# Routed token rows turned by VectorE's 32x32 blocks instead of TensorE transposes

## The diff under test

In stage 1 a split row is laid out so that the four chunks (high and low half, two chunks of 128 features) alternate element by element, and a quarter of a row holds 32 features of each chunk. ScalarE, not VectorE, casts the high half; TensorE's transposes of stage 1 read every fourth element. In stage 3 four loads, two issued by SyncE and two by ScalarE, put the quarters of the rows on four groups of 32 partitions, 256 bytes for each row and quarter; one VectorE instruction transposes all 32x32 blocks of a tile into `x_t`. The tails are loaded by a DMA of their own, eight bytes a row. TensorE's transposes of stage 3 and the PSUM copies go.

```diff
+QUADS = 4
+QW = ROW // QUADS
+        x_quad = [t[:, :, :].rearrange("p a n -> p (a n)")[:, 0:SUB * ROW].rearrange("p (t n) -> p t n", n=QW)
+                  for t in x_split[0:2]]
+        def x_half(i, hl):
+            return x_split[i % 3][:, :, 0:ROW].rearrange("p a (f h c) -> p h a c f", h=2, c=DC)[:, hl]
+        def by_chunk(t):
+            return t[:, :, :].rearrange("p a (c f) -> p a c f", c=DC)
...
             def load_slots(j, par, half, first=False):
                 if not first:
-                    wait_ge(sp, s_tr2, j - 1)
-                    wait_ge(sp, s_tail, j - 1)
+                    wait_ge(sp, s_xt2, j - 1)
                 r = sp.value_load(tab_x[0:1, ds(j, 1)], min_val=0, max_val=SPARE)
-                if half:
-                    src, dst = rows(slots_x, r, P), x_split[par][:, 0:1, :]
-                else:
-                    src, dst = rows(slots_x, r, TILE), x_split[par][:, :, :]
-                sp.dma_start(dst, src).then_inc(s_xs_in[par], 16)
+                n = P if half else TILE
+                for qd in range(QUADS if first else QUADS // 2):
+                    src = slots_x[ds(r, n), qd * QW:(qd + 1) * QW].rearrange("(b t) f -> t b f", t=32)
+                    sp.dma_start(x_quad[par][qd * 32:(qd + 1) * 32, 0:n // 32, :], src).then_inc(s_xs_in[par], 16)
+
+            def load_tail(j, par, half, first=False):
+                if not first:
+                    wait_ge(sp, s_to, j - 1)
+                r = sp.value_load(tab_x[0:1, ds(j, 1)], min_val=0, max_val=SPARE)
+                subs = 1 if half else SUB
+                sp.dma_start(tail[par][:, 0:subs, :].bitcast(f16),
+                             slots_x[ds(r, subs * P), ROW:].rearrange("(a p) d -> p a d", p=P)).then_inc(s_tail[par], 16)
...
                 load_pj(j, par, first=isinstance(j, int) and j == 1)
+                load_tail(j, par, this, first=isinstance(j, int) and j == 1)
...
+            def split_x_hi(i):                       # ScalarE
+                par = i % 2
+                if i >= 3:
+                    act.wait_ge(s_scat[1 - par], 64 * ((i - 3) // 2 + 1))
+                    act.wait_ge(s_tr, i - 2)
+                act.wait_ge(s_xn, 2 * i + 2)
+                nc.scalar.copy(x_half(i, 0), by_chunk(xn[par])).then_inc(s_hl, 1)
+
+            def load_quads(j, par, half):            # ScalarE's queue
+                act.wait_ge(s_xt2, j - 1)
+                act.nop(nofuse=True)
+                r = act.value_load(tab_x[0:1, ds(j, 1)], min_val=0, max_val=SPARE)
+                n = P if half else TILE
+                for qd in range(QUADS // 2, QUADS):
+                    src = slots_x[ds(r, n), qd * QW:(qd + 1) * QW].rearrange("(b t) f -> t b f", t=32)
+                    act.dma_start(x_quad[par][qd * 32:(qd + 1) * 32, 0:n // 32, :], src).then_inc(s_xs_in[par], 16)
...
             for i in range(1, NA):
-                gelu(i, i % 2, b_s)
+                gelu(i, i % 2, b_s, banks=(0, 1))
+                split_x_hi(i + 1)
+                gelu(i, i % 2, b_s, banks=(2, 3))
...
-            def step2(j, par, half=False):
+            def step2(j, par, half=False, following=None):
+                if following is not None:
+                    load_quads(j + 2, par, following)
                 act.wait_ge(s_bfc_in[par], nth(j, par))
                 gelu(R0 + j, par, b_fc[par], n=P if half else TILE)
...
+                if u % 3 == 1 and NA + 1 + u // 3 < SHARED:
+                    split_x_hi(NA + 1 + u // 3)
...
-            def split_x_hi(i):                       # VectorE
-                par = i % 2
-                if i >= 3:
-                    dve.wait_ge(s_scat[1 - par], 64 * ((i - 3) // 2 + 1))
-                    dve.wait_ge(s_tr, i - 2)
-                wait_ge(dve, s_xn, 2 * i + 2)
-                ve.tensor_copy(x_split[i % 3][:, :, 0:D], xn[par][:, :, :]).then_inc(s_hl, 1)
-
             def split_x_lo(i):
                 par = i % 2
                 wait_ge(dve, s_hl, 2 * i + 1)
-                ve.tensor_tensor(x_split[i % 3][:, :, D:ROW], xn[par][:, :, :], x_split[i % 3][:, :, 0:D],
-                                 ALU.subtract).then_inc(s_hl, 1)
+                ve.tensor_tensor(x_half(i, 1), by_chunk(xn[par]), x_half(i, 0), ALU.subtract).then_inc(s_hl, 1)
...
-            def copy_slots(j, par, n=TILE):
-                dve.wait_ge(s_tr2, j + 1)
+            def turn_slots(j, par, n=TILE):
+                dve.wait_ge(s_xs_in[par], nth(j, par, 16 * QUADS))
                 if not (isinstance(j, int) and j < 2):
-                    dve.wait_ge(s_to, j - 1)
-                keep_tail(par, n // P)
-                dve.wait_ge(s_mm1, BANKS * (R0 + j - 1))
-                ve.tensor_copy(x_t[:, par, :, 0:n], tr16[:, :].rearrange("p (c n) -> p c n", n=TILE)[:, :, 0:n]
-                               ).then_inc(s_xt2, 1)
+                    dve.wait_ge(s_mm1, BANKS * (R0 + j - 1))
+                ve.transpose(x_t[:, par, :, 0:n].rearrange("p c (b t) -> p b c t", t=32),
+                             x_quad[par][:, 0:n // 32, :].rearrange("p b (r c) -> p b c r", r=32)).then_inc(s_xt2, 1)
...
                 if u == 29:
-                    copy_first(side16[u % 2])
+                    turn_slots(0, 0)
+                if u == 30:
+                    turn_slots(1, 1, n=P)
...
+            def transpose_quads(src, out=tr16):
+                for hl in range(2):
+                    for c in range(DC):
+                        for a in range(SUB):
+                            n = (hl * DC + c) * TILE + a * P
+                            chunk = src[:, a, 0:ROW].rearrange("p (f k) -> p k f", k=2 * DC)
+                            ins = nc.tensor.transpose(out[:, n:n + P],
+                                                      chunk[:, hl * DC + c, :], ident_h[:, :])
...
-            def body2(j, par, prev=False, this=False, following=False):
+            def body2(j, par, prev=False, this=False):
                 up2(j, par, this)
-                tr2(j + 1, 1 - par, following)
                 down2(j - 1, 1 - par, prev)
```

More of the change, by code:

```diff
@@ L267, in moe_attention_block @@
         s_table = sem("s_table")
-        s_tail = sem("s_tail")
+        s_tail = sem2("s_tail")
         s_to = sem("s_to")
@@ L546, in _, with body2 @@
             load_pj(0, 0, first=True)
+            load_tail(0, 0, False, first=True)
             load_slots(2, 0, is_half(2))
-            def body2(j, par, slots=None):
+            def body2(j, par, slots=None, this=False):
                 if j is not LAST:
@@ L555, in body2 @@
                 load_pj(j, par, first=isinstance(j, int) and j == 1)
+                load_tail(j, par, this, first=isinstance(j, int) and j == 1)
             LAST = ROUTED - 1
-            body2(1, 1, slots=(is_half(3),))
+            body2(1, 1, slots=(is_half(3),), this=True)
             body2(2, 0, slots=(is_half(4),))
             with pairs(sp, 3, MIXED - 3) as j:
-                body2(j, 1, slots=(True,))
+                body2(j, 1, slots=(True,), this=True)
                 body2(j + 1, 0, slots=(False,))
             for j in range(MIXED - 3, MIXED + 2):
-                body2(j, j % 2, slots=(is_half(j + 2),))
+                body2(j, j % 2, slots=(is_half(j + 2),), this=is_half(j))
             with pairs(sp, MIXED + 2, ROUTED - 2) as j:
@@ L754, in _ @@
             nc.scalar.mul(w_shared[0][:, 0:HID], w_stage[0][:, 0:HID], WS).then_inc(s_w0_hi[0], 1)
+            split_x_hi(0)
             act.wait_ge(s_w0_in[1], 16)
@@ L759, in _ @@
             act.wait_ge(s_bt, 1)
+            split_x_hi(1)
             gelu(0, 0, b_s, first=True)
             for i in range(1, NA):
-                gelu(i, i % 2, b_s)
+                gelu(i, i % 2, b_s, banks=(0, 1))
+                split_x_hi(i + 1)
+                gelu(i, i % 2, b_s, banks=(2, 3))
                 if i == 2:
@@ L814, in _ @@
             gelu(R0, 0, b_fc[0], banks=(2, 3))
+            load_quads(2, 0, False)
             act.wait_ge(s_w_out[3], 16 * (JOBS // 4))
[L816 to L821, removed]
+            with pairs(act, 1, MIXED - 1) as j:
+                step2(j, 1, half=True, following=True)
+                step2(j + 1, 0, following=False)
+            step2(MIXED - 1, 1, half=True, following=False)
+            step2(MIXED, 0, following=False)
+            with pairs(act, MIXED + 1, ROUTED - 3) as j:
+                step2(j, 1, following=False)
+                step2(j + 1, 0, following=False)
+            step2(ROUTED - 3, 1, following=False)
+            step2(ROUTED - 2, 0)
             step2(ROUTED - 1, 1)
@@ L910, in front_b @@
                     normalize(norm)
-                if split is not None:
-                    split_x_hi(split)
                 if route is not None:
@@ L994, in _ @@
                 split_h(i, i % 2, banks=(0,))
-                front_b(norm=i + 1, split=i + 1)
-                split_h(i, i % 2, banks=(1, 2))
+                front_b(norm=i + 1)
```

(38 more changed lines are left out.)

## The program it belongs to

```python
xn = layernorm(x)                                        # over 256 columns
scale = xn[:, ::128].reshape(8, 1024)
attn = softmax((xn @ k.T) * scale[:, None, :]) @ v
shared = gelu(xn @ Wfc_s + bfc_s) @ Wproj_s + bproj_s    # 256 -> 1024 -> 256
top_p, top_i = top_k(softmax(xn @ Wr), 2); top_p /= top_p.sum(-1)
routed = sum(gate[:, e] * (gelu(xn @ Wfc[e] + bfc[e]) @ Wproj[e] + bproj[e]) for e in range(8))
out = x + attn + shared + routed
```

## The kernel as it stood

| | before |
|---|---|
| median of 3 runs | 794.96 us (793.83 to 796.13) |
| the profiled execution | 796.73 us, span 794.9 us |
| TensorE busy (matmuls) | 772.2 us, 97% |
| VectorE, ScalarE, GpSimd busy | 469.0, 439.2, 237.7 us |
| granted TensorE clock | 0.998 |
| chain that ended last | TensorE 81%, VectorE 11% |
| DMA packets | 65,499, of them 12,240 under 512 B; 129.17 MB |

### Profiler output for the unedited kernel

One profiled execution on the slowest core, in us unless ns is written; L12 is line 12 of the kernel. 1 busy time (PEld: TensorE's weight loads), 2 busy tenths in 40 slices (PEclk: granted clock), 3 DMA queues, 4 the chain that ended last, 5 costly groups with the idle time before them and its releaser, 6 DMA issues.

```text
span 794.9 us, 21218 instructions
## 1 busy us (share of the span) xinstructions
PE 772.2 (97%) x7222; PEld 659.1 (83%) x7222; DVE 469.0 (59%) x1216; ACT 439.2 (55%) x844; POOL 237.7 (30%) x274
## 2 busy tenths in 40 slices
PE   4899999999999999999999999999999999999998
PEld 3788876777776777999999999999899998988887
DVE  5878858888887796444434434443344433336776
ACT  5456347666667775465546554555445554455552
POOL 4354435555555762021111121121111221110000
PEclk9999999999999999999999999999999999999999
DMA  9532321566656857555422446536454536304564
GB/s 309 187 128 95 101 80 64 187 216 213 213 189 214 317 223 264 187 162 157 135 67 67 160 141 211 158 122 208 127 163 151 173 119 199 110 31 147 160 200 146
DMA packets 65499, 129.17 MB, mean 163 GB/s; under 512 B 12240, under 2 KB 47280, under 8 KB 59040
## 3 DMA queue, kind: packets, MB, share of 16 engines
q1 hardware_dynamic: 58960, 110.65, 43.5%
q0 software_dynamic: 6480, 17.77, 5.9%
HBM read 88.27 MB, written 40.13 MB: 162 GB/s over the span
## 4 chain that ended last, share of the span: by engine, by line
PE 81%; DVE 11%; issue 4%; POOL 2%; DMA 1%; SPq 0%; DVEq 0%; another core or an unknown queue 0%; POOLq 0%
PE ps_h L1318 33%; PE ps_v L1338 33%; PE ps_v L1458 5%; PE ps_h L1390 5%; PE ps_t L1254 2%; DVE xn L889 2%; PE ps_t L1404 2%; DVE prob L1018 2%; POOL slots_x L662 1%; DVE p_t L1032 1%; DVE acc L1040 1%; DMA b_rows<-in_L_ffn_bfc_s_dram 1%; DVE x_t L839 1%; DVE h_split L938 0%; DVE x_split L898 0%
## 5 line engine op out<-in xcount | busy, mean ns | idle before, releaser
L938 DVE TENSOR_TENSOR h_split<-h,h_split 128x512 f16<-128x512 f32 (+1 forms) x224 | 142.8, 646 | 153.2 <-ACT h_split L747 152.0
L741 ACT ACTIVATE h<-ps_h,b_fc 128x256 f32<-128x256 f32 (+1 forms) x320 | 126.0, 444 | 170.6 <-PE ps_h L1318 170.6
L1318 PE MATMUL ps_h<-x_t,w_split 128*128 128x256 f16 (+1 forms) x1920 | 193.3, 261 | 0.4 <-issue 0.4
L1338 PE MATMUL ps_v<-w_stage,h_split 128*128 128x256 f16 x1704 | 192.6, 273 | 0.0
L1318 PEld LDWEIGHTS ps_h<-x_t,w_split 128*128 128x128 f16 x1920 | 170.4, 98 | 17.6 <-issue 0.6
L1338 PEld LDWEIGHTS ps_v<-w_stage,h_split 128*128 128x128 f16 x1704 | 165.1, 98 | 18.4
L700 POOL DMA_INDIRECT tokens_y<-prob,to_i x71 | 72.9, 1027 | 341.3 <-DMA tokens_y<-prob,to_i 202.8
L747 ACT CAST h_split<-h 128x512 f16<-128x512 f32 (+1 forms) x224 | 130.8, 584 | 10.1
L741 ACT ACTIVATE h<-ps_h,b_t 128x256 f32<-128x256 f32 x128 | 53.5, 468 | 75.9 <-PE ps_h L1318 75.9
L1318 PE MATMUL ps_h<-x_t,w_shared 128*128 128x256 f16 x768 | 90.4, 280 | 0.0
L1458 PE MATMUL ps_v<-v_split,p_t 128*128 128x256 f16 x768 | 89.0, 272 | 0.0
(11 more groups left out here) (155 smaller groups left out, 633.9 us busy)
## 6 DMA issues: line engine op xcount, KB each, us to landing
w_split<-wpack SPq DMA_DIRECT2D x17, 1024.0 KB, 5.4
w_stage<-wpack SPq DMA_DIRECT2D x17, 1024.0 KB, 5.3
wpack<-w_split SPq DMA_DIRECT2D x8, 1024.0 KB
wpack<-h_split SPq DMA_DIRECT2D x8, 1024.0 KB, 4.9
y_rows<-tokens_y SPq DMA_DIRECT2D x32, 256.0 KB, 3.3
x_split<-slots_x SPq DMA_DIRECT2D x31, 258.0 KB
b_pj<-bias_e SPq DMA_DIRECT2D x40, 128.5 KB
w_stage<-in_L_ffn_Wfc_dram SPq DMA_DIRECT2D x4, 1024.0 KB
```

Of the source, the lines that this page charges most:

```text
L741: ins = nc.scalar.activation(h32[:, hc, 0:n], ps_h[:, hc * TILE:hc * TILE + n], ACT.Gelu_apprx_tanh, bias=bias[:, hc:hc + 1], scale=1.0 / WS)
L938: ve.tensor_tensor(h_split[par][:, 1, 2 * b:2 * b + 2, 0:n], h32[:, 2 * b:2 * b + 2, 0:n], h_split[par][:, 0, 2 * b:2 * b + 2, 0:n], ALU.s ...
L1318: ins = mm(ps_h[:, hc * TILE:hc * TILE + cols], wv[:, wl, c, hc * P:(hc + 1) * P], x[:, xl * DC + c, 0:cols], start=n == 0, stop=n == 3 * ...
L1338: ins = mm(ps_y[a][:, :], h_split[par][:, xl, c, a * P:(a + 1) * P], wv[:, wl, c, :], start=n == 0, stop=n == 3 * HC - 1)
```

## On the chip

Run time stayed within half a per cent, down by 0.47%.

| | before | after |
|---|---|---|
| median of 8 runs each | 795.04 us (793.69 to 796.13) | 791.22 us (789.16 to 792.21) |
| ratio, 95% interval | | 0.9953 (0.9941 to 0.9964) |
| span of the profiled execution | 794.9 us | 788.6 us |

The change makes the kernel faster by 3.8 us, a quarter of the 14.5 us that were forecast. From the page of the kernel after: its span and the busy times, and its two hardware queues, SyncE's first and ScalarE's second.

What follows compares the result with a forecast made beforehand. The prediction took TensorE to bound the kernel where the change acts. From 795 us, less 16 for the removed transposes and plus 1.5 for two small costs, it forecast 780.5 us, range 774 to 798.

Steps and rivals of the forecast that it cites:

- TensorE bounds the routed tiles: Full routed tile: 48 matmuls up, eight transposes and 48 matmuls down run on TensorE without a gap, 10.93 us a period.
- removing its transposes of 0.45 us a tile: Routed stage: 31 full tiles at 0.45 us and nine half tiles at half that save 16 us.
- VectorE's 32x32 turn: Routed tiles: under 2 us for 1,024 elements a partition, with some 3.6 us before it delays the next matmuls up.
- The first two tiles' loads and the front: Attention's end and shared front: loads on VectorE's path and 128 transposes at stride four cost 1 to 2 us together.
- the strided transposes of TensorE: Shared front: 128 transposes read x at a stride of four elements, within the joint cost of 1 to 2 us.
- ScalarE's cast as free: Casts moved to ScalarE: they fit, as it is busy for 51.52 of 100 us; no cost was put on them.
- The rival, that DMA cannot keep up with the small packets: Routed tile loads: at 94 ns a packet, 11.6 us a period, ending about 815 us; slower by over 0.3%: chance 0.18.

## Afterwards

### Why the prediction was wrong

The change made the kernel faster, from 795.04 to 791.22 us, but by 3.8 us where 14.5 were forecast. The time lay in the forecast range of 774 to 798 us; the gain was a quarter of the forecast. **The main cause of the shortfall is a new wait where attention hands over to the routed tiles**, 5.7 us in the trace: SyncE now issues eight loads of x there instead of two, 5.43 us of issuing, and the 1 MB of weights for the first routed matmuls stands behind them. It is issued 6.54 us after the first x load instead of 2.66, lands at 317.7 us, and TensorE, which waited 4.82 us, starts at 317.81. Before the change the same weights landed at 311.0 us and TensorE started at 311.10, so any delay of this load was time lost. With the weights issued ahead of the x loads and nothing else in the change altered, the kernel took 784.98 us (793.99 before the change, beside it). The hand-over, from the probability transposes of the third last attention unit to the matmuls up of the second routed tile, then takes 21.98 us, as long as before the change (22.14), where the change has 27.88.

Step by step:

- *TensorE bounds the routed tiles, and removing its transposes of 0.45 us a tile saves 16 us there.* Right. The period of a full tile fell from 10.93 to 10.48 us, and the part from the second routed tile to the end from 469.60 to 454.85 us. By the same rate of 0.45 us the 30 full and eight half tiles turned in that part make 15.3 us; 14.75 were measured. The other two tiles' transposes lie in the hand-over.
- *VectorE's 32x32 turn, which takes the place of the transposes, stays beside the path.* Right. It takes 1.24 us, estimated at under 2, and ends 2.5 us before the next matmuls up begin.
- *The first two tiles' loads and the front, which now handles x with a stride of four elements, cost 1 to 2 us together.* This is the step that failed. Put by judgement, it was mis-sized by about 7 us: the trace shows 5.74 us at the hand-over and 3.28 in stage 1 (the front of the first eight tiles), less 0.57 in attention, 8.45 us in all. The traced executions lie 6.3 us apart and the medians 3.8, so some 2.5 us of the shortfall belong to no stretch.
  - At the hand-over the prediction looked at the wrong waiter. It put the loads on VectorE's path; VectorE had turned the first tile by 312.63 us, 5.2 us before TensorE started. It was the weights that were late, through their place in SyncE's queue. Of the 5.74 us, 4.44 are the longer wait (4.82 less 0.38 us) and 1.96 the slower matmuls after it (24 in 4.74 us and not 2.78; the granted clock from 315 to 320 us is 0.50, its level of 1.2 GHz, after TensorE had idled for 4.82 us; with the weights first it is 1.00 there and they take 2.79 us). The 12 transposes that left this stretch give back about 0.7. A page of the Trainium skill, "DMA: Bandwidth & Descriptors", section "Rules for kernel authors", says that spreading DMAs over several issuing engines brings no bandwidth and only saves the time to issue them. That issuing time is what stood in the way here, 5.43 us of it on one queue, though no run here tried the first tiles' loads on two.
  - In the front the prediction named the strided transposes of TensorE. Their weight loads grew only from 98 to 114 ns. It took ScalarE's cast as free because ScalarE was busy for 51.52 of 100 us, a stretch of the routed stage (500 to 600 us) in which no such cast runs: the 16 casts start between 6.6 and 245.7 us. And it overlooked the price of stride four on the other two operations: the cast on ScalarE takes 1.35 us strided and 0.62 plain, VectorE's subtraction 1.33 us strided and 0.69 plain, and VectorE waited 9.1 us in all for the strided cast, 2.3 for the plain one. With the split row laid out plainly the kernel took 784.35 us, with the cast back on VectorE as well 786.47 us (in both, the routed stage turns other features than it should, the same number of bytes). By the traces both the stride and the cast's place on ScalarE cost time in stage 1; in attention a plain cast on ScalarE would have saved 3.5 us (194.17 against 197.69), and the stride eats it up (197.25). How the front's loss divides between stride and hand-over to ScalarE within stage 1 is not shown: it rests on single traces, in which the start alone varies by 1.7 us and the rest of stage 1, with the same front, by about 1 us.
- *The rival, that DMA cannot keep up with the small packets (815 us).* It did not come. The routed rows' loads on ScalarE's queue are 18,624 packets of at most 256 bytes that take 2.9% of 16 engines' 788.6 us, which is 20 ns a packet, far below the queue's mean of 94 ns that the rival put in as a bound. The DMA share of the routed stage rose from 0.51 to 0.58, and TensorE was busy for 100.00 of the 100 us from 500 to 600.

With the weights first and the front as before, both losses undone, the kernel took 779.65 us, 14.3 us less than the 793.99 us of before beside it (its routed stage turns other features than it should, so this is a measure of the losses and no kernel to use): the saving was sized well, and the two costs were not.

### What to carry to other kernels

When one DMA becomes several, read which other transfers stand behind it in the same issuing queue, above all at a change of stage, where no earlier work hides them; a large load that TensorE needs first goes ahead of the small ones. The trace of before can tell how much delay such a load bears: here it landed 0.1 us before its matmuls. When a layout is changed to suit a later step, price every operation that writes or reads it at its new stride, also those on engines with idle time. A cost put by judgement beside a sum of measured terms is the term to look at longest.

### What the runs showed of the hardware

- A stride of four float16 elements (8 bytes) doubled the cast on ScalarE (0.62 to 1.35 us for 512 elements a partition) and VectorE's subtraction (0.69 to 1.33 us), and made a weight load of TensorE 16 ns longer. The Trainium skill's page "SBUF — State Buffer", section "Door 1: The DMA port swizzle (why `[64,N]` ≈ `[32,N]`)", gives SBUF lines of 16 bytes, wants at least two accesses to a line for full bandwidth, and counts a stride up to eight bf16 elements as free. This case differs, with two accesses to 16 bytes at its stride of four, and the measurement decides; no other stride was run.
- Loads of 256-byte packets cost the DMA engines 20 ns a packet (2.9% of 16 engines' 788.6 us over 18,624 packets), about a fifth of the 94 ns of the packets of the kernel before, 1.9 KB on average.
- VectorE's turn of 1,024 float16 elements a partition by 32x32 blocks took 1.24 us, 0.56 us more than the copy out of PSUM that it replaced (0.68 us).
